# Differential attention: the transposed probabilities become the weights of the value matmuls

## The chip, the core and the metric

The kernel runs on one core of a Trainium2 chip. The metric is the device time of one execution in microseconds (us). The engines are TensorE (PE in the rows, PEld for its weight loads), VectorE (DVE), ScalarE (ACT), GpSimd (POOL) and SyncE (SP), each with its own instruction stream; semaphores order them. TensorE reads from SBUF and writes to PSUM, of which the kernel uses eight banks of 128 x 512 float32.

## The reference, cut to what matters

Four layers follow one another: differential attention, routed experts, cross attention, and a ternary FFN. Only the first is changed. Its core, for 4 batches, 16 heads, 512 queries, 512 keys, and heads 16 wide:

```python
s1 = jnp.einsum('bhqd,bhkd->bhqk', q1, k1) * SCALE + attn_mask
s2 = jnp.einsum('bhqd,bhkd->bhqk', q2, k2) * SCALE + attn_mask
attn = jax.nn.softmax(s1, axis=-1) - lam * jax.nn.softmax(s2, axis=-1)
out = jnp.einsum('bhqk,bhkd->bhqd', attn, v)
rms = jnp.sqrt(jnp.mean(out * out, axis=-1, keepdims=True) + EPS)
```

## The kernel before, in words

The attention layer is one loop over steps. A step `u` is one tile of 128 queries of one head, so 4 steps make a head, 64 steps (`UNITS`) a batch, and 256 steps the layer; the last batch has 32 more steps (`TAIL`) that only drain what is behind. Every engine runs the same loop, and each kind of work has a lag in steps, given by constants (L148). The order of each engine's instructions is therefore written out by hand.

In step u, TensorE does the two score matmuls of the tile (`scores`, L350; bf16, 96 rows deep, one for each of the two softmax maps). They go to four PSUM banks in rotation, so each waits (`masked`) until VectorE has read the scores of two steps earlier out of the same bank. It then does, where they are due, the value matmuls of a head (`values`), a transposition of 128 keys x 512 queries of the combined probabilities (`turn`, L359, head and tile of 11 steps earlier), the turning back of a head's output (`turn_out`, L376), and one of the batch's other products (`product`: the q and k projections L310, v L316, the output projection L328, and transpositions L305 and L322), at the steps that `PLAN` lists.

VectorE in step u first waits for both scores of the step (`ready`), then combines the two exponentials of the tile of 6 steps earlier (`combine`, L576), and reads each of the two score banks once, adding the mask and taking the maximum (`add_mask`, L558). It also inverts row sums and makes the coefficient of the second map once per head (L562, L567), and helps the projections with `split` (L521). ScalarE exponentiates (L454) and copies each transposed tile from PSUM to `attnT` (L462). GpSimd makes two bfloat16 parts of each projection (L280, L282), and SyncE's DMAs pack them and fetch the masks.

The value work of one head before: in a step that is the first of a head, four matmuls with `v` (128 keys x 32 columns, the head's 16 and 16 that follow) as weights and `attnT` (512 queries) moving. Each writes its own 32 partitions of bank 6 (`value_ps`), one for each block of 128 keys. VectorE copies the bank to `value_part` (L581) in the same step. Two steps later TensorE turns it back with four transpositions (L376), and VectorE adds the four key blocks with a reduction (L587, `gather`) and scales the result into `o_heads` (L593, `scale_gathered`).

Of the kernel before, what the change touches and what calls it, by code (L numbers as in the profile page):

```python
# [11 lines left out]
ALU = mybir.AluOpType  # L12
ACT = mybir.ActivationFunctionType
AX = mybir.AxisListType

P = 128
BATCH, SEQ, DIM = 4, 512, 256
TOK_TILES = SEQ // P
# [55 lines left out]
def diff_attention(nc, ctx_outer, T, A):  # L74
# [6 lines left out]
    with ExitStack() as ctx:  # L81
        def sb(name, shape, dt=F32):
            return ctx.enter_context(nc.sbuf_tensor("a_" + name, shape, dt))

        def sem(name):
# [22 lines left out]
        raw_w = prob[:, 1, 0:2, :, :]  # L108
        attn = sb("attn", [P, 2, TOK_TILES, SEQ])
        attnT = sb("attnT", [P, TOK_TILES + 2, SEQ])  # L110
        value_part = sb("value_part", [P, SEQ])

        v = sb("v", [P, TOK_TILES, DIM + DH])
        o_heads = sb("o_heads", [P, HEADS, TOK_TILES, DH])
# [7 lines left out]
        row_sum = sb("row_sum", [P, 2, MAPS, TOK_TILES])  # L122
        row_inv = sb("row_inv", [P, HEADS, MAPS, TOK_TILES])
        coef = sb("coef", [P, 2, TOK_TILES])
        o_sum = sb("o_sum", [P, TOK_TILES, DH])
        small = sb("small", [P, 3, HEADS * TOK_TILES])
        norm_now = sb("norm_now", [P, 3 * TOK_TILES])
        stats = sb("stats", [P, ALL_TILES, 6])
# [7 lines left out]

        names = ("x_in w_in w_ready rest_in small_in dve_setup act_setup zero_ready ctx_in mask_in0 mask_in1 "
                 "xn_ready in_turned in_copied qk_mm part1 part2 part3 packed0 packed1 v_mm v_copied "
                 "scores masked exp combined coef_ready rest_ready turned attnT_ready values value_copied out_turned gathered "
                 "ms_ready rms_ready on_ready on_turned oT_ready wo_mm x_added dve_own").split()  # L140


# [2 lines left out]
        START_BANKS = score_ps + turn_ps  # L145
        UNITS = HEADS * TOK_TILES

        COEF, COMBINE, TURN, COPY, VALUES, COPY_VALUES, TURN_OUT, GATHER = 5, 6, 11, 11, 16, 16, 18, 18  # L148
        OUT_SQUARES, OUT_ROOT, OUT_NORM, NEXT_XN = 14, 15, 16, 28


# [47 lines left out]
        def place(h, k):  # L199

            return k + TOK_TILES if k < 2 and h % 2 else k
# [4 lines left out]
        with nc.Block() as block:  # L206
# [89 lines left out]
            def _(pe):  # L296
# [65 lines left out]
                def values(b, h, w):  # L362

                    pe.wait_ge(S["attnT_ready"], b * UNITS + w + TOK_TILES)
                    if h == 0:
                        pe.wait_ge(S["v_copied"], b * 2 + w // UNITS * 2 + 2)
                    if not (isinstance(b, int) and b == 0 and w == 0):
                        pe.wait_ge(S["gathered"], b * HEADS + w // TOK_TILES)
                    for k in range(TOK_TILES):
                        mm = pe.matmul(value_ps[32 * k:32 * (k + 1), :], v[:, k, h * DH:h * DH + 32], attnT[:, place(h, k), :], start=True, stop=True)  # L370
                    mm.then_inc(S["values"], 1)

                def turn_out(b, w):
                    pe.wait_ge(S["value_copied"], b * HEADS + w // TOK_TILES + 1)
                    for q in range(TOK_TILES):
                        mm = pe.transpose(value_ps[:, q * P:(q + 1) * P], value_part[:, q * P:(q + 1) * P], ident[:, :])  # L376
                    mm.then_inc(S["out_turned"], 1)

                pe.wait_ge(S["zero_ready"], 1)

                def body(b, u, first, last, tail):
                    if not tail:
                        scores(b, u)
                    if (s := stage(u, VALUES, first, tail)) and s[1] == 0:
                        values(b, s[0], s[2])
                    if (s := stage(u, TURN, first, tail)):
                        turn(b, *s)
                    if (s := stage(u, TURN_OUT, first, tail)) and s[1] == 0:
                        turn_out(b, s[2])
                    for kind, i, o in planned(u, first, last) if not tail else []:  # L390
                        order = [p[1:] for p in plan(first, last)]
                        n = order.index((kind, i, o))
                        if n or not first:

                            before = order[n - 1] if n else ("qk", 5, 0)
                            pe.wait_ge(*released(*before[:2], b + before[2]))
                        product(kind, i, b + o)
                    if tail:
                        for at, kind, i, _ in PLAN:
                            if kind in ("turn_o", "out") and at + UNITS == u:  # L400
                                if (kind, i) == ("turn_o", 0):
                                    pe.wait_ge(*released("v", 1, b))
                                else:
                                    pe.wait_ge(*released(*{("turn_o", 1): ("turn_o", 0), ("out", 0): ("turn_o", 1), ("out", 1): ("out", 0)}[kind, i], b))
                                if (kind, i) == ("out", 0):
                                    pe.wait_ge(S["oT_ready"], b * 2 + 2)
                                product(kind, i, b)
# [75 lines left out]
            def _(dve):  # L483
# [92 lines left out]
                    dve.scalar_tensor_tensor(out=attn[:, h % 2, q, :], in0=prob[:, h % 2, q, 1, :], scalar=coef[:, h % 2, q:q + 1],  # L576
                                             in1=prob[:, h % 2, q, 0, :], op0=ALU.mult, op1=ALU.add).then_inc(S["combined"], 1)

                def copy_values(b, w):
                    dve.wait_ge(S["values"], b * HEADS + w // TOK_TILES + 1)  # L580
                    dve.tensor_copy(value_part[:, :], value_ps[:, :]).then_inc(S["value_copied"], 1)  # L581

                def gather(b, w):

                    own.wait()
                    dve.wait_ge(S["out_turned"], b * HEADS + w // TOK_TILES + 1)
                    dve.tensor_reduce(o_sum[:, :, :], value_ps[:, :].rearrange("p (q g d) -> p q d g", q=TOK_TILES, g=4)[:, :, 0:DH, :],  # L587
                                      AX.X, ALU.add).then_inc(S["gathered"], 1)

                def scale_gathered(b, h, w):  # L590

                    dve.wait_ge(S["gathered"], b * HEADS + w // TOK_TILES + 1)
                    own.done(dve.tensor_tensor(o_heads[:, h, :, :], o_sum[:, :, :],  # L593
                                               row_inv[:, h, 0, :].rearrange("p (q a) -> p q a", a=1).broadcast_to([P, TOK_TILES, DH]), ALU.mult))

                oh = o_heads[:, :, :, :].rearrange("p h q d -> p (h q) d")

                def squares():
                    own.wait()
                    own.done(dve.tensor_tensor(o_norm[:, :, :, :].rearrange("p q h d -> p (q h) d"), oh, oh, ALU.mult))  # L600
                    own.wait()
                    dve.tensor_reduce(small[:, 1, :], o_norm[:, :, :, :].rearrange("p q h d -> p (q h) d"), AX.X, ALU.add).then_inc(S["ms_ready"], 1)
# [12 lines left out]
                    dve.tensor_tensor(xq, job_ps[:, :], xq, ALU.add).then_inc(S["x_added"], 1)  # L615

                def body(b, u, first, last, tail):
                    mixed, sums, copied, out = (stage(u, lag, first, tail) for lag in (COMBINE, COEF, COPY_VALUES, GATHER))
                    copied = copied if copied and copied[1] == 0 else None
                    sums = sums if sums and sums[1] == 0 else None  # L620
                    out = out if out and out[1] == 0 else None
                    if sums:

                        dve.wait_ge(S["exp"], (b * UNITS + sums[2] + TOK_TILES) * MAPS)
                    if not tail:
                        ready(b, u)
                    if mixed:
                        combine(b, *mixed)
                    if copied:
                        copy_values(b, copied[2])  # L630
                    if sums:
                        invert_sums(sums[0])
                    if not tail:
                        add_mask(u, 0)
                    if sums:
                        coefficients(sums[0])
                    if out:
                        gather(b, out[2])
                    if not tail:
                        add_mask(u, 1)  # L640
                    if out:
                        scale_gathered(b, out[0], out[2])
                    if not first and (tail or u < UNITS):
                        c = b if tail else b - 1
                        at = u - UNITS if tail else u
                        if at == OUT_SQUARES:
                            squares()
                        if at == OUT_NORM:
                            rms_norm(c)
                        for when, kind, i, _ in PLAN:  # L650
                            if kind == "out" and at == when + 1:
                                add_out(i, c)
                    if not tail:
                        if u == NEXT_XN and not last:
                            if not first:
                                dve.wait_ge(S["on_turned"], b * 2)
                            normalise_x(b + 1)
                        for kind, i, o in planned(u, first, last, SPLIT_JOB):
                            if kind == "qk":
                                split(i, b + o)  # L660
# [12 lines left out]
                dve.wait_ge(S["x_added"], BATCH * 2)  # L673


DVE_A = HEADS + HEADS + 1 + 1 + 2

# [1166 lines left out]
```

## Time and profile before

| | us |
|---|---|
| median of three runs | 1768.64 |
| lowest and highest | 1768.34, 1772.31 |
| the profiled execution | 1769.62 |
| its span, first to last instruction | 1767.6 |

The first 15 of the 40 slices of the span are the attention layer. In them VectorE is busy at 9 tenths or more nearly throughout, TensorE at 7 to 8, ScalarE at 8, and the granted TensorE clock is between 7 and 9 tenths of its full 2.4 GHz. A span of a matmul in the rows has a modelled end, so a group's span is a little longer than the time after which the next can start.

### The profile page before, as it was taken

Reading aid. Unit: us, or ns where it says so; the run is one execution under the profiler, and the core shown is the slowest. Engines: PE = TensorE matmul, PEld = TensorE weight load, DVE = VectorE, ACT = ScalarE, POOL = GpSimd, SP = SyncE. Lnnn points to the kernel's source line nnn. Section 1 sums busy time; section 2 is a strip of 40 time slices with the busy share of each in tenths; the row PEclk is TensorE's granted clock in tenths of the full one; section 3 lists DMA queues with packets and bytes.
Section 4 is the critical chain, followed back from the end, with each engine's and each line's share of the span. In section 5 each row is a group of like instructions: output and inputs, shape, how many; then the busy total and the mean of one; then the engine's idle time right before and its main releaser. Section 6 shows DMA issues by size and latency. Waiting matters only on the chain. (4 is left out here: it accounts for less than half of the span.)

```text
span 1767.6 us, 21285 instructions
## 1 busy us (share of the span) xinstructions
PE 1327.8 (75%) x6125; PEld 709.0 (40%) x6126; DVE 1317.3 (75%) x2641; ACT 855.7 (48%) x1820; POOL 448.1 (25%) x279
## 2 busy tenths in 40 slices
PE   4778887778878774389995888988898898845332
PEld 1334354344434433379993322522532252232111
DVE  3999999999999996423334798079349718957996
ACT  3888888788988992111211233133123214317440
POOL 3202200310120000300003066057126406714451
PEclk8999889998998997589997999999999999975556
DMA  6767633753474322931115000000000000010001
GB/s 190 199 180 218 174 109 118 185 158 123 131 199 123 119 96 69 351 116 36 36 36 166 11 1 12 0 1 1 12 0 0 0 0 0 0 49 1 0 0 48
DMA packets 101332, 144.31 MB, mean 82 GB/s; under 512 B 8368, under 2 KB 63872, under 8 KB 100864
## 3 DMA queue, kind: packets, MB, share of 16 engines
q1 hardware_dynamic: 95808, 135.49, 25.4%
q0 software_dynamic: 1984, 4.72, 0.9%
q10 hardware_dynamic: 3456, 3.15, 0.5%
q8 instruction: 32, 0.52, 0.1%
q14 instruction: 52, 0.43, 0.1%
HBM read 107.41 MB, written 10.75 MB: 67 GB/s over the span
## 5 line engine op out<-in xcount | busy, mean ns | idle before, releaser
L454 ACT ACTIVATE a_prob<-a_prob,a_neg_max 128x512 f32<-128x512 f32 x512 | 366.7, 718 | 58.3 <-DVE a_neg_max L558 51.1
L558 DVE CUSTOM_DVE_ANT_0 a_prob<-a_bank,a_mask 128x512 f32<-128x512 f32 x512 | 336.7, 677 | 5.3 <-PE a_bank L350 5.3
L350 PE MATMUL a_bank<-a_k_packed,a_q_packed 96*128 96x512 bf16 x512 | 193.6, 412 | 130.8 <-DVE a_neg_max L558 116.3
L1309 ACT ACTIVATE c_prob<-c_scores 128x1024 f32<-128x1024 f32 x128 | 130.3, 1024 | 252.2 <-PE c_scores L1221 252.2
L1410 DVE TENSOR_SCALAR c_prob<-c_prob 128x1024 f32<-128x1024 f32 x128 | 198.9, 1608 | 16.8 <-ACT c_prob L1309 14.8
L576 DVE SCALAR_TENSOR_TENSOR a_attn<-a_prob,a_coef 128x512 f32<-128x512 f32 x256 | 202.8, 792 | 7.1 <-PE a_bank L359 3.4
L1169 POOL TENSOR_TENSOR c_key_sum<-c_key_sum,c_prob 128x1024 f32<-128x1024 f32 x64 | 168.7, 2635 | 64.2 <-DVE c_prob L1410 59.9
L1230 PE MATMUL c_values<-c_prob,c_v 128*64 128x512 f32 x512 | 142.9, 646 | 48.9 <-DVE c_oT L1391 48.9
L359 PE MATMUL a_bank<-ident,a_attn 128*128 128x128 f32 x1024 | 171.0, 293 | 9.2 <-ACT a_attnT L462 9.1
L359 PEld LDWEIGHTS a_bank<-ident,a_attn 128*128 128x128 f32 x1024 | 130.7, 150 | 94.3 <-ACT a_attnT L462 45.5
L280 POOL TENSOR_TENSOR a_part<-a_rest,a_v 128x512 bf16<-128x512 f32 x32 | 45.5, 1423 | 440.9 <-DVE a_rest L521 440.9
L462 ACT COPY a_attnT<-a_bank 128x512 f32<-128x512 f32 x256 | 145.1, 568 | 10.5 <-PE a_bank L359 8.3
L350 PEld LDWEIGHTS a_bank<-a_k_packed,a_q_packed 96*128 96x128 bf16 x512 | 51.4, 101 | 244.5 <-DVE a_neg_max L558 216.6
L1221 PE MATMUL c_scores<-c_qT,c_kT 64*128 64x512 f32 x512 | 145.5, 650 | 5.2 <-DVE c_qT L1384 3.3
L1169 POOL TENSOR_TENSOR c_key_sum<-c_prob 128x1024 f32<-128x1024 f32 x32 | 77.0, 2408 | 275.0 <-DVE c_prob L1410 275.0
L1389 DVE RECIPROCAL c_recip<-c_sums 128x512 f32<-128x512 f32 x32 | 107.1, 3348 | 8.3 <-PE c_sums L1254 8.3
L454 ACT ACTIVATION_READ_ACCUMULATOR a_prob<-a_prob,a_neg_max 128x1 f32 x512 | 96.8, 189 | 0.0
L925 ACT ACTIVATE b_hiddenT<-b_bank,b_b_t 128x128 f32<-128x128 f32 x96 | 27.4, 369 | 138.4 <-PE b_bank L878 138.4
L878 PE MATMUL b_bank<-b_x_slotsT,b_w 128*128 128x128 f32 x768 | 90.6, 280 | 1.3 <-ACT b_x_slotsT L915 1.3
L878 PEld LDWEIGHTS b_bank<-b_x_slotsT,b_w 128*128 128x128 f32 x768 | 90.4, 197 | 2.2 <-issue 1.7
L1230 PEld LDWEIGHTS c_values<-c_prob,c_v 128*64 128x64 f32 x512 | 29.0, 141 | 148.6 <-issue 106.7
L887 PE MATMUL b_bank<-b_w_all,b_hiddenT 128*128 x384 | 84.9, 379 | 0.0
(251 smaller groups left out, 2000.5 us busy)
## 6 DMA issues: line engine op xcount, KB each, us to landing
a_mask<-in_mask_Bx16xSxS_ff_dram SPq DMA_DIRECT2D x64, 1024.0 KB, 5.4
b_w_all<-in_L_ffn_W_dram SPq DMA_DIRECT2D x16, 1024.0 KB, 14.2
a_k_packed<-a_part SPq DMA_DIRECT2D x96, 128.0 KB, 4.4
a_q_packed<-a_part SPq DMA_DIRECT2D x96, 128.0 KB, 5.4
x_sorted<-zeros SPq DMA_DIRECT2D x26, 128.0 KB, 5.6
b_x_slots<-x_sorted SPq DMA_DIRECT2D x26, 128.0 KB, 2.1
b_y_sorted<-b_y_slots ACTq DMA_DIRECT2D x24, 128.0 KB, 1.7
a_oT<-in_ctx_dram SPq DMA_DIRECT2D x4, 512.0 KB, 4.1
```

The costliest lines, as they stand in the source:

```text
L350: pe.matmul(score_ps[n % 4][:, :], q_packed[:, hm, q * P:(q + 1) * P], k_packed[:, hm, :], start=True, stop=True).then_inc(S["scores"], 1)
L359: mm = pe.transpose(turn_ps[w % 2][:, q * P:(q + 1) * P], attn[:, h % 2, q, k * P:(k + 1) * P], ident[:, :])
L454: act.activation(tile, tile, ACT.Exp, bias=neg_max[:, h % 2, q, m:m + 1], scale=-1.0, accum_out=row_sum[:, h % 2, m, q:q + 1]).then_inc(S[ ...
L462: act.copy(attnT[:, place(h, k), :], turn_ps[w % 2][:, :]).then_inc(S["attnT_ready"], 1)
L558: dve.tensor_tensor_reduce(prob[:, h % 2, q, m, :], score_ps[(u * MAPS + m) % 4][:, :], mask[:, h % 2, q, :], -1.0, 3.0e38, ALU.add, ALU.m ...
L576: dve.scalar_tensor_tensor(out=attn[:, h % 2, q, :], in0=prob[:, h % 2, q, 1, :], scalar=coef[:, h % 2, q:q + 1], in1=prob[:, h % 2, q, 0, ...
L878: mm = pe.matmul(psum[2 + 2 * r + f // 4][:, (f % 4) * P:(f % 4 + 1) * P], w1[:, r, k * FF + f * P:k * FF + (f + 1) * P], x_slotsT[:, r, k ...
L1169: s = pool.tensor_tensor(acc, begin, prob[:, p % 2, k, :, :], ALU.add)
L1221: mm = pe.matmul(score_ps[:, 2 * (k % 2) + m, :], kT[rows, p, k * P:(k + 1) * P], qT[rows, p, :], start=True, stop=True)
L1230: mm = pe.matmul(value_ps[m * HD:(m + 1) * HD, g % 2, :], v[:, k, (2 * g + m) * HD:(2 * g + m + 1) * HD], prob[:, g % 2, k, m, :], start=k ...
L1309: act.activation(prob[:, p % 2, k, :, :], score_ps[:, 2 * (k % 2):2 * (k % 2) + 2, :], ACT.Exp).then_inc(S["exp"], 1)
L1410: dve.tensor_scalar(tile, tile, LOW, HIGH, ALU.max, ALU.min).then_inc(S["clipped"], 1)
```

## The change

The value matmuls swap their operands. For each of the four query tiles and four key blocks, 128 x 128 of `attnT` are now the weights and the head's 16 columns of `v` move. The four key blocks add up in PSUM, so a head's output stands in bank 6 as 128 queries x (4 tiles x 16), in the orientation that `o_heads` wants. The copy, the four transpositions back and the reduction are gone; VectorE scales straight out of PSUM, one step after the value matmuls instead of two. The wait of `squares` is now on the count of `gathered`.

```diff
-        COEF, COMBINE, TURN, COPY, VALUES, COPY_VALUES, TURN_OUT, GATHER = 5, 6, 11, 11, 16, 16, 18, 18
+        COEF, COMBINE, TURN, COPY, VALUES, GATHER = 5, 6, 11, 11, 16, 17
@@ TensorE
-                    for k in range(TOK_TILES):
-                        mm = pe.matmul(value_ps[32 * k:32 * (k + 1), :], v[:, k, h * DH:h * DH + 32], attnT[:, place(h, k), :], start=True, stop=True)
+                    for q in range(TOK_TILES):
+                        for k in range(TOK_TILES):
+                            mm = pe.matmul(value_ps[:, q * DH:(q + 1) * DH], attnT[:, place(h, k), q * P:(q + 1) * P], v[:, k, h * DH:(h + 1) * DH],
+                                           start=k == 0, stop=k == TOK_TILES - 1)
                     mm.then_inc(S["values"], 1)
-
-                def turn_out(b, w):
-                    pe.wait_ge(S["value_copied"], b * HEADS + w // TOK_TILES + 1)
-                    for q in range(TOK_TILES):
-                        mm = pe.transpose(value_ps[:, q * P:(q + 1) * P], value_part[:, q * P:(q + 1) * P], ident[:, :])
-                    mm.then_inc(S["out_turned"], 1)
@@ VectorE
-                def copy_values(b, w):
+                def gather(b, h, w):
+
                     dve.wait_ge(S["values"], b * HEADS + w // TOK_TILES + 1)
-                    dve.tensor_copy(value_part[:, :], value_ps[:, :]).then_inc(S["value_copied"], 1)
-
-                def gather(b, w):
-
-                    own.wait()
-                    dve.wait_ge(S["out_turned"], b * HEADS + w // TOK_TILES + 1)
-                    dve.tensor_reduce(o_sum[:, :, :], value_ps[:, :].rearrange("p (q g d) -> p q d g", q=TOK_TILES, g=4)[:, :, 0:DH, :],
-                                      AX.X, ALU.add).then_inc(S["gathered"], 1)
-
-                def scale_gathered(b, h, w):
-
-                    dve.wait_ge(S["gathered"], b * HEADS + w // TOK_TILES + 1)
-                    own.done(dve.tensor_tensor(o_heads[:, h, :, :], o_sum[:, :, :],
-                                               row_inv[:, h, 0, :].rearrange("p (q a) -> p q a", a=1).broadcast_to([P, TOK_TILES, DH]), ALU.mult))
+                    dve.tensor_tensor(o_heads[:, h, :, :], value_ps[:, 0:TOK_TILES * DH].rearrange("p (q d) -> p q d", d=DH),
+                                      row_inv[:, h, 0, :].rearrange("p (q a) -> p q a", a=1).broadcast_to([P, TOK_TILES, DH]), ALU.mult
+                                      ).then_inc(S["gathered"], 1)
 
-                def squares():
-                    own.wait()
+                def squares(c):
+                    dve.wait_ge(S["gathered"], (c + 1) * HEADS)
```

TensorE's order around the value matmuls of one head, before. Bank 6 is `value_ps`; `a_q_packed` and `a_k_packed` are the score operands; x4 is a count of equal instructions in a row.

```order
L350 MATMUL a_bank<-a_k_packed,a_q_packed 128x512 x2
L370 MATMUL a_bank<-a_attnT,a_v 32x512 x4
L359 MATMUL a_bank<-ident,a_attn 128x128 x4
L350 MATMUL a_bank<-a_k_packed,a_q_packed 128x512 x2
L359 MATMUL a_bank<-ident,a_attn 128x128 x4
L350 MATMUL a_bank<-a_k_packed,a_q_packed 128x512 x2
L359 MATMUL a_bank<-ident,a_attn 128x128 x4
L376 MATMUL a_bank<-ident,a_value_part 128x128 x4
```

The same place in the changed kernel, whose lines are two less for the same code up to there.

```order
L348 MATMUL a_bank<-a_k_packed,a_q_packed 128x512 x2
L369 MATMUL a_bank<-a_v,a_attnT 128x16 x16
L357 MATMUL a_bank<-ident,a_attn 128x128 x4
L348 MATMUL a_bank<-a_k_packed,a_q_packed 128x512 x2
L357 MATMUL a_bank<-ident,a_attn 128x128 x4
L348 MATMUL a_bank<-a_k_packed,a_q_packed 128x512 x2
L357 MATMUL a_bank<-ident,a_attn 128x128 x4
```

Sixteen value matmuls stand where four stood, between the scores of one step and those of the next; the four transpositions two steps later are gone.

VectorE's order before, in the step of a head's values and the first part of the next.

```order
L576 SCALAR_TENSOR_TENSOR a_attn<-a_prob,a_coef 128x512
L581 COPY a_value_part<-a_bank 128x512
L558 ISA a_prob,a_neg_max<-a_bank,a_mask 128x512
L558 ISA a_neg_max 128x1
L558 ISA a_prob,a_neg_max<-a_bank,a_mask 128x512
L558 ISA a_neg_max 128x1
L576 SCALAR_TENSOR_TENSOR a_attn<-a_prob,a_coef 128x512
L562 RECIPROCAL a_row_inv<-a_row_sum 128x8
```

VectorE's order in the changed kernel, from the same combination to the end of the next step, where the scaling now stands.

```order
L568 SCALAR_TENSOR_TENSOR a_attn<-a_prob,a_coef 128x512
L550 ISA a_prob,a_neg_max<-a_bank,a_mask 128x512
L550 ISA a_neg_max 128x1
L550 ISA a_prob,a_neg_max<-a_bank,a_mask 128x512
L550 ISA a_neg_max 128x1
L568 SCALAR_TENSOR_TENSOR a_attn<-a_prob,a_coef 128x512
L554 RECIPROCAL a_row_inv<-a_row_sum 128x8
L550 ISA a_prob,a_neg_max<-a_bank,a_mask 128x512
L550 ISA a_neg_max 128x1
L559 SCALAR_TENSOR_TENSOR a_coef<-a_row_sum,a_neg_lam,a_row_inv 128x4
L550 ISA a_prob,a_neg_max<-a_bank,a_mask 128x512
L574 TENSOR_TENSOR a_o_heads<-a_bank,a_row_inv 128x64
```

The copy of the bank is gone from the first step, and the scaling stands one step after it, reading the bank itself.

## Rows read from the trace of the kernel before

**Rows 1.** The page: busy time by engine, then in 40 slices of the span.

```profile
PE 1327.8 (75%) x6125; PEld 709.0 (40%) x6126; DVE 1317.3 (75%) x2641; ACT 855.7 (48%) x1820; POOL 448.1 (25%) x279
...
PE   4778887778878774389995888988898898845332
...
DVE  3999999999999996423334798079349718957996
```

**Rows 2.** Windows: start:end, length, busy us (x instructions) by engine, granted clock, DMA.

```profile
35.40:664.30 628.90, 495.48 (x2530) 262.44 (x2529) 612.12 (x1647) 537.73 (x1333) 78.23 (x60) 0.92 0.52 151
```

**Rows 3.** Waits of TensorE in 35.4 to 664.3 us: total, times, longest.

```profile
PE a_bank L350 <- DVE a_neg_max L558: 116.3, 227, 1.9
```

**Rows 4.** Timeline of VectorE around one head's values: start us, us, engine, line.

```profile
297.59 0.23 DVE L593 TENSOR_TENSOR a_o_heads<-a_o_sum,a_row_inv 128x64 f32<-128x64 f32 x1
297.73 0.76 DVE L576 SCALAR_TENSOR_TENSOR a_attn<-a_prob,a_coef 128x512 f32<-128x512 f32 x1
...
300.27 0.70 DVE L581 COPY a_value_part<-a_bank 128x512 f32<-128x512 f32 x1
300.87 0.69 DVE L558 CUSTOM_DVE_ANT_0 a_prob<-a_bank,a_mask 128x512 f32<-128x512 f32 x1
...
302.09 0.76 DVE L576 SCALAR_TENSOR_TENSOR a_attn<-a_prob,a_coef 128x512 f32<-128x512 f32 x1
```

**Rows 5.** Timeline of VectorE at the reduction of the head before.

```profile
296.65 0.43 DVE L587 TENSOR_REDUCE a_o_sum<-a_bank 128x64 f32<-128x256 f32 x1
296.98 0.69 DVE L558 CUSTOM_DVE_ANT_0 a_prob<-a_bank,a_mask 128x512 f32<-128x512 f32 x1
```

**Rows 6.** Timeline of TensorE around the same head's values.

```profile
297.74 0.39 PE L350 MATMUL a_bank<-a_k_packed,a_q_packed 96*128 96x512 bf16 x1 [0.55 <-DVE a_neg_max L558]
298.06 1.06 PE L370 MATMUL a_bank<-a_attnT,a_v 128*32 128x512 f32 x8
299.06 0.66 PE L359 MATMUL a_bank<-ident,a_attn 128*128 128x128 f32 x4
299.55 0.60 PE L350 MATMUL a_bank<-a_k_packed,a_q_packed 96*128 96x512 bf16 x2
```

**Rows 7.** Timeline of TensorE at another head, and the window it lies in.

```profile
272.63 1.12 PE L359 MATMUL a_bank<-ident,a_attn 128*128 128x128 f32 x4
273.54 1.06 PE L350 MATMUL a_bank<-a_k_packed,a_q_packed 96*128 96x512 bf16 x2
...
271.50:274.70 3.20, 3.20 (x16) 1.54 (x9) 3.20 (x8) 2.60 (x7) 0.00 (x0) 0.50 0.21 38
```

**Rows 8.** Timeline of TensorE at the router matmuls, then float32 matmuls of the experts.

```profile
704.29 3.65 PE L848 MATMUL b_bank<-ident,b_xn 128*128 128x128 f32 x16 [9.99 <-DVE b_xn L704]
707.73 2.13 PE L838 MATMUL b_bank<-b_router,b_w 128*128 128x8 f32 x16
709.72 1.07 PE L848 MATMUL b_bank<-ident,b_xn 128*128 128x128 f32 x8
710.62 2.42 PE L838 MATMUL b_bank<-b_router,b_w 128*128 128x8 f32 x16
712.89 1.95 PE L848 MATMUL b_bank<-ident,b_xn 128*128 128x128 f32 x8
714.63 6.83 PE L838 MATMUL b_bank<-b_router,b_w 128*128 128x8 f32 x32
...
835.78 4.41 PE L878 MATMUL b_bank<-b_x_slotsT,b_w 128*128 128x128 f32 x38
```

**Rows 9.** Windows over the router's stretch; the clock is the third number from the right.

```profile
704.40:707.70 3.30, 3.30 (x16) 3.30 (x17) 3.30 (x12) 1.75 (x3) 0.00 (x0) 0.50 1.12 357
708.40:711.60 3.20, 3.20 (x31) 3.20 (x31) 0.00 (x0) 1.24 (x3) 0.00 (x0) 1.00 1.03 410
711.80:721.00 9.20, 9.20 (x46) 9.20 (x45) 0.00 (x0) 2.46 (x3) 0.00 (x0) 0.50 1.03 410
```

**Rows 10.** Timeline of TensorE in the drain after the last step.

```profile
671.78 1.06 PE L370 MATMUL a_bank<-a_attnT,a_v 128*32 128x512 f32 x8 [0.59 <-DVE a_o_sum L587]
...
675.88 1.06 PE L370 MATMUL a_bank<-a_attnT,a_v 128*32 128x512 f32 x8 [0.68 <-DVE a_o_sum L587]
```

More of the change, by code:

```diff
@@ L110, in diff_attention @@
         attnT = sb("attnT", [P, TOK_TILES + 2, SEQ])
-        value_part = sb("value_part", [P, SEQ])
         v = sb("v", [P, TOK_TILES, DIM + DH])
@@ L124, in diff_attention @@
         coef = sb("coef", [P, 2, TOK_TILES])
-        o_sum = sb("o_sum", [P, TOK_TILES, DH])
         small = sb("small", [P, 3, HEADS * TOK_TILES])
@@ L138, in diff_attention @@
                  "xn_ready in_turned in_copied qk_mm part1 part2 part3 packed0 packed1 v_mm v_copied "
-                 "scores masked exp combined coef_ready rest_ready turned attnT_ready values value_copied out_turned gathered "
+                 "scores masked exp combined coef_ready rest_ready turned attnT_ready values gathered "
                  "ms_ready rms_ready on_ready on_turned oT_ready wo_mm x_added dve_own").split()
@@ L387, in body @@
                         turn(b, *s)
-                    if (s := stage(u, TURN_OUT, first, tail)) and s[1] == 0:
-                        turn_out(b, s[2])
                     for kind, i, o in planned(u, first, last) if not tail else []:
@@ L617, in body @@
                 def body(b, u, first, last, tail):
-                    mixed, sums, copied, out = (stage(u, lag, first, tail) for lag in (COMBINE, COEF, COPY_VALUES, GATHER))
-                    copied = copied if copied and copied[1] == 0 else None
+                    mixed, sums, out = (stage(u, lag, first, tail) for lag in (COMBINE, COEF, GATHER))
                     sums = sums if sums and sums[1] == 0 else None
@@ L628, in body @@
                         combine(b, *mixed)
-                    if copied:
-                        copy_values(b, copied[2])
                     if sums:
@@ L636, in body @@
                         coefficients(sums[0])
-                    if out:
-                        gather(b, out[2])
                     if not tail:
@@ L641, in body @@
                     if out:
-                        scale_gathered(b, out[0], out[2])
+                        gather(b, out[0], out[2])
                     if not first and (tail or u < UNITS):
@@ L646, in body @@
                         if at == OUT_SQUARES:
-                            squares()
+                            squares(c)
                         if at == OUT_NORM:
@@ L673, in _ @@
                 dve.wait_ge(S["x_added"], BATCH * 2)
-DVE_A = HEADS + HEADS + 1 + 1 + 2
+DVE_A = HEADS + 1 + 1 + 2
 EXPERTS = 8
```

## The prediction, made before the changed kernel was run

> **What bounds the kernel now.** I read the page first, its slices next, then the windows, then the timeline around one head. The page's totals hide the matter: TensorE and VectorE are both busy for 75% of the span, but in the slices of the attention layer VectorE stands at 9 and TensorE at 7 or 8 [rows 1]. The window from the first mask addition to the last score says it in one row: of 628.9 us VectorE is busy 612.1, TensorE 495.5 and ScalarE 537.7, at a mean granted clock of 0.92 [rows 2]. That is 628.9 / 64 = 9.83 us for each of the 64 heads. The waits give the direction: TensorE sat 116.3 us at its score matmuls until VectorE had emptied a bank [rows 3]. So VectorE is the bound, and TensorE is not far behind: its idle time in the whole layer is 628.9 - 495.5 = 133.4 us.
>
> How far TensorE can fall behind matters as much. Scores go to four banks, two for each step. The second score of a values step starts at 297.74, released by the mask addition that ended at 297.59 [rows 4, 6]. From 297.59 VectorE has two steps of work for which the scores are already there or just coming; it begins the step after them at 302.09 [rows 4]. That is 4.50 us in which TensorE must do the rest of its step and the next pair of scores, or VectorE stands still.
>
> **What the change removes.** Counted from start to start, the copy costs VectorE 300.87 - 300.27 = 0.60 us [rows 4], and the reduction 296.98 - 296.65 = 0.33 [rows 5]. The scaling stays, at 297.73 - 297.59 = 0.14 [rows 4], one step later and out of PSUM; no row has this read, the dearest neighbour is the reduction out of PSUM at 0.33, so its surplus is 0 to 0.19 us per head. I take 0, since the output has the same shape, and keep 64 x 0.19 = 12 us for the upper end; below 0 it cannot help, since 0.14 was all it cost. VectorE's work per head falls by 0.93 us, so its pace would be 9.83 - 0.93 = 8.90 us, and 60 us would be won if nothing else were late. ScalarE's 537.7 / 64 = 8.4 us would still be under that [rows 2]. On TensorE the four values matmuls go, 299.06 - 298.06 = 1.00 us [rows 6], and four transpositions, which at the rate of those in rows 6 (299.06 to 299.55) take 0.49.
>
> **What it adds.** A float32 matmul shows as two records each with its own 128-column weight load: the router's 32 matmuls are 64 records, 16 + 16 + 32 [rows 8]. So 16 matmuls are 32 records. Two rows price one. At a clock of 1.00, 38 records of the experts' matmul (128 columns moving) take 4.41 us; less one record's 0.28 us, over 37 gaps, that is 0.112 us [rows 8]. At 0.50, 32 router records with 8 columns moving take 6.83 us, 0.213 each [rows 8, 9]. The few moving columns do not make a record cheaper at that clock: it is twice the price of 128 columns at the full one. The router's first 16 records, 2.13 us over both clocks, say the same. So a head's values take 32 x 0.112 = 3.58 us at 2.4 GHz, and 32 x 0.213 = 6.82 at 1.2, instead of 1.49 for both groups before. Even at 2.4 GHz this adds 64 x 2.09 = 134 us of work to an engine that had 133 us idle.
>
> **Which clock.** This decides the size. At the router TensorE was busy without a gap from 704.4 to 721.0. During 16 transpositions (704.3 on) the clock was 0.50 and then it rose to 1.00; it held from 708.4 to 711.6, with 8 transpositions and the router's matmuls, and it was 0.50 again from 711.8 to 721.0, while the matmuls with 8 columns went on [rows 8, 9]. So a stream with few moving columns, however busy, did not keep the clock. The new values move 16 columns for 128 loaded, and last longer than the 3.2 us for which the router had 2.4 GHz. I expect a head's values to begin at 2.4 GHz mostly, as the layer stands at 0.92, and the clock to fall during them or right behind them; the transpositions and scores that follow are dense and bring it back.
>
> The Trainium skill, "TensorE: Matmul & The Clock Gate", Part 4, says of transpositions that the full clock does not engage for them, since they do not count as busy in the same way. The rows above disagree for these float32 ones, as 16 of them in a row were followed by 1.00. By the page the layer, with half of its other records transpositions, would run at 1.2 GHz throughout, which is rival C below.
>
> **The sum.** With the copy gone and the scaling moved one step on, VectorE's cover is 4.50 - 0.60 - 0.14 = 3.76 us. TensorE's chain from the same release is: 298.06 - 297.59 = 0.47 to the values' start, the values, then turn and pair of scores. These take 300.15 - 299.06 = 1.09 at 2.4 GHz (the pair starts at 299.55 and lasts 0.60) [rows 6], and at a window clock of 0.50, 273.54 - 272.63 + 1.06 = 1.97 [rows 7]. Three kinds of head:
> - values at 2.4 GHz, clock lower behind them: 0.47 + 3.58 + 1.97 = 6.02, a stall of 2.26, a head of 11.16 us;
> - the clock falls midway, values of (3.58 + 6.82) / 2 = 5.20: chain 7.64, stall 3.88, head 12.78;
> - values wholly at 1.2: chain 9.26, stall 5.50, head 14.40.
>
> I weigh them 0.6, 0.3 and 0.1, a choice, since the clock was 1.00 for some nine tenths of the layer and 5.20 is only a midpoint: 6.70 + 3.83 + 1.44 = 11.97 us, 2.14 more than 9.83, over 64 heads +137 us. Heads in which a projection also stands between the values and the next scores would add, and a stall that ends early would take away; I leave both out. The drain is no cover: there the values come every 675.88 - 671.78 = 4.10 us [rows 10], and four transpositions, their copies and the new values are at least 2 us more, like the heads before. The sum is against the profiled execution: 1769.62 + 137 = 1906.6 us, and its own time is 1.0 above the median of 1768.64, so about 1905. Own range 1830 (all heads of the first kind give 1769.6 + 85 = 1855, less a third of the stalls for cover not counted) to 1980 (the weights 0.2, 0.5, 0.3 give 1991).
>
> **Rivals.**
> A, the clock holds at 2.4 GHz through the values. For it: 0.92 in the layer. Against it: the router [rows 9]. Chain 0.47 + 3.58 + 1.09 = 5.14, stall 1.38, head 10.28, +29 us: about 1797. Still slower.
> B, the other side: the value loads hide behind the idle of TensorE and VectorE's saving comes through. Mechanism: 16 columns moving let a weight load start sooner than 128 do, so that a record at 2.4 GHz costs under the limit. The limit is a chain of 3.76, values of 3.76 - 0.47 - 1.09 = 2.20 us, 0.069 per record. For it: the old values' weight loads of 32 columns stood close together, eight records in 1.06 us [rows 6]. Against it: 0.213 for 8 columns at half the clock, which is 0.107 at the full one. At or below 0.069 it gives -60 us: 1710. Between 0.069 and 0.107 it crosses zero when the stall equals the 0.93 saved: values of 3.13 us, 0.098 per record.
> C, the clock stays at 1.2 GHz nearly all through: heads of 14.40, +292 us: 2062. For it: TensorE's mix loses its fullest matmuls. Against it: rows 9, where dense transpositions raised the clock.
> D, the change shifts the load without effect, as the numbers nearly cancel at 2.4 GHz with a little more lead than I count: within 5 us of before. It needs a stall of 0.93, 0.45 less than in A.
>
> **Chances.** Forecast 0.72; A 0.09; B 0.09; C 0.06; D 0.04. What this kernel's measurement tells from no change is about 0.3%, 5 us. So faster by more: 0.09 from B. Within: D and a little of A, 0.05. Slower: 0.86. The range 1790 to 1980 holds the forecast's own cases and most of A; it leaves out B, C, D and the edges, some 0.2.
>
> **What the changed profile would show.** The values as 32 records of TensorE per head, 3.6 us long at 1.00 and up to 6.8 at 0.50. The layer's mean clock down from 0.92 to 0.7 or 0.8. VectorE's share in the layer down from 97% to some 75%, with about 3 us of idle per head just before the step behind the values, ended by the score matmul. TensorE's wait at scores well under 116 us. VectorE without the copy and the reduction, its busy time 60 us less or more than that. Later layers as before. Wrong would be: a record of 0.07 us or less (then B), no idle of VectorE behind the values, a clock still at 0.9 (then A).

## The result: slower by 8.75%, and the profile after

The changed kernel takes 1923.58 us in the median of four runs (1918.01 to 1924.96), the kernel before 1768.49. The ratio is 1.0875, with a 95% interval of 1.0846 to 1.0903. The forecast was 1905, its range 1790 to 1980. The profiled execution of the changed kernel has a span of 1923.2 us, 155.6 more than before.

The first view is the page of the changed kernel: busy time by engine, and its slices.

```profile
PE 1573.1 (82%) x7402; PEld 1028.5 (53%) x7406; DVE 1266.0 (66%) x2513; ACT 850.1 (44%) x1820; POOL 447.7 (23%) x279
...
PE   4899999989999999963999878898899889874332
...
DVE  4878777767777776534333368916935944968996
...
PEclk8878777777777776655899989999999999996566
```

Set beside [rows 1], TensorE and VectorE have changed places in the attention layer: TensorE is now at 8 or 9 tenths, VectorE mostly at 7. Before, the clock in the slices of the layer stood at 8 or 9 tenths (the text ahead of the prediction says 7 to 9); now it is mostly at 7. VectorE's total fell by 51.3 us, TensorE's rose by 245.3.

The windows over the layer, first mask addition to last, and over the drain behind it. The numbers are start:end, length, busy us (x instructions) of TensorE, its weight loads, VectorE, ScalarE and GpSimd, then granted clock and DMA:

```profile
35.90:804.10 768.20, 717.83 (x3738) 558.20 (x3736) 563.72 (x1527) 531.89 (x1332) 78.06 (x60) 0.76 0.43 124
804.10:840.00 35.90, 30.97 (x150) 29.18 (x149) 8.43 (x16) 8.82 (x17) 0.00 (x0) 0.53 0.00 0
```

The first row answers to [rows 2]. The layer went from 628.9 to 768.2 us, from 9.83 to 12.00 us per head, and the granted clock from 0.92 to 0.76. VectorE works 563.7 us of it and stands still for 204.5, or 3.2 us per head. Its waits in that window say for what (the columns are total, times, longest):

```profile
DVE a_attn L568 <- PE a_bank L348: 163.4, 56, 7.9
DVE a_attn L568 <- PE a_bank L357: 26.3, 34, 2.4
```

L568 is the combination that opens a step, behind the wait for the step's scores (L348). The 56 waits on the scores are 2.9 us each in the mean, about one for each head. The opposite wait, of TensorE's scores for VectorE, fell from the 116.3 us of [rows 3] to 40.4:

```profile
PE a_bank L348 <- DVE a_neg_max L550: 40.4, 96, 1.6
```

The timelines of TensorE and VectorE at one head, whose values lie wholly at half clock (the window row stands last). It is the extreme case, one of three such heads in the layer:

```profile
410.18 1.03 PE L348 MATMUL a_bank<-a_k_packed,a_q_packed 96*128 96x512 bf16 x2 [3.71 <-issue]
411.00 6.90 PE L369 MATMUL a_bank<-a_v,a_attnT 128*128 128x16 f32 x32
417.74 1.09 PE L357 MATMUL a_bank<-ident,a_attn 128*128 128x128 f32 x4
418.63 1.06 PE L348 MATMUL a_bank<-a_k_packed,a_q_packed 96*128 96x512 bf16 x2
...
419.73 0.75 DVE L568 SCALAR_TENSOR_TENSOR a_attn<-a_prob,a_coef 128x512 f32<-128x512 f32 x1 [6.51 <-PE a_bank L348]
...
411.00:418.00 7.00, 7.00 (x35) 7.00 (x34) 1.97 (x5) 0.82 (x4) 0.00 (x0) 0.50 0.79 223
```

TensorE goes without a gap through 32 records, the transposition and the pair of scores, which end at 418.63 + 1.06 = 419.69. VectorE starts 0.04 us later, after 6.51 us of standing still. This is the chain of the prediction. A head whose values are at full clock looks like this (the last row is the start of the next head's block):

```profile
300.29 3.64 PE L369 MATMUL a_bank<-a_v,a_attnT 128*128 128x16 f32 x32
303.78 0.72 PE L357 MATMUL a_bank<-ident,a_attn 128*128 128x128 f32 x4
304.29 1.06 PE L348 MATMUL a_bank<-a_k_packed,a_q_packed 96*128 96x512 bf16 x2
...
309.83 0.60 PE L357 MATMUL a_bank<-ident,a_attn 128*128 128x128 f32 x4
310.27 0.60 PE L348 MATMUL a_bank<-a_k_packed,a_q_packed 96*128 96x512 bf16 x2
310.70 0.51 PE L369 MATMUL a_bank<-a_v,a_attnT 128*128 128x16 f32 x4
```

Its values take 3.64 us, and the next head's begin 10.41 us after their start. Behind this block VectorE has residual and normalization work of a batch to do, so it stands still for less than in most heads. The clock falls right behind the block: the pair at 304.29 takes 1.06 us, the price that [rows 7] show at half clock. It is back before the next block: the pair at 310.27 takes 0.60 us, as in [rows 6].

### The profile page after: what moved, and what is told of

Read it like the earlier page. It is cut to its first block and busy times, and to the rows that moved or that the text cites. A ratio compares the mean times of both kernels' runs of the same rounds, so it can differ in the third digit from the quotient of the medians.

```text
span 1923.2 us, 23644 instructions
## 1 busy us (share of the span) xinstructions
PE 1573.1 (82%) x7402; PEld 1028.5 (53%) x7406; DVE 1266.0 (66%) x2513; ACT 850.1 (44%) x1820; POOL 447.7 (23%) x279
## 5 line engine op out<-in xcount | busy, mean ns | idle before, releaser
L568 DVE SCALAR_TENSOR_TENSOR a_attn<-a_prob,a_coef 128x512 f32<-128x512 f32 x256 | 206.4, 807 | 195.0 <-PE a_bank L348 163.4
L369 PEld LDWEIGHTS a_bank<-a_v,a_attnT 128*128 128x128 f32 x2048 | 300.2, 234 | 6.3 <-ACT a_attnT L454 2.0
L369 PE MATMUL a_bank<-a_v,a_attnT 128*128 128x16 f32 x2048 | 298.5, 295 | 1.2 <-ACT a_attnT L454 1.2
L348 PE MATMUL a_bank<-a_k_packed,a_q_packed 96*128 96x512 bf16 x512 | 206.7, 473 | 56.2 <-DVE a_neg_max L550 40.4
L357 PE MATMUL a_bank<-ident,a_attn 128*128 128x128 f32 x1024 | 215.9, 351 | 0.8 <-ACT a_attnT L454 0.8
L357 PEld LDWEIGHTS a_bank<-ident,a_attn 128*128 128x128 f32 x1024 | 179.1, 194 | 59.5 <-issue 39.9
L348 PEld LDWEIGHTS a_bank<-a_k_packed,a_q_packed 96*128 96x128 bf16 x512 | 60.2, 118 | 125.2 <-DVE a_neg_max L550 80.4
L1198 PEld LDWEIGHTS c_scores<-c_qT,c_kT 64*128 64x128 f32 x512 | 39.9, 188 | 110.7 <-issue 75.7
```

What stands on the lines that cost most here:

```text
L348: pe.matmul(score_ps[n % 4][:, :], q_packed[:, hm, q * P:(q + 1) * P], k_packed[:, hm, :], start=True, stop=True).then_inc(S["scores"], 1)
L357: mm = pe.transpose(turn_ps[w % 2][:, q * P:(q + 1) * P], attn[:, h % 2, q, k * P:(k + 1) * P], ident[:, :])
L369: mm = pe.matmul(value_ps[:, q * DH:(q + 1) * DH], attnT[:, place(h, k), q * P:(q + 1) * P], v[:, k, h * DH:(h + 1) * DH], start=k == 0, s ...
L1198: mm = pe.matmul(score_ps[:, 2 * (k % 2) + m, :], kT[rows, p, k * P:(k + 1) * P], qT[rows, p, :], start=True, stop=True)
```

## The experiments

Each edit below is made to the changed kernel, except in `bf_before`, where it is made to the kernel before. Each ran against the kernel before on the same chip; ratios are to that kernel. Its median was 1765.91 to 1768.49 us in the four sessions, so differences between runs of two sessions are good to 2 or 3 us. The theory: VectorE's saving is real, but 32 weight loads per head in front of the scores outlast VectorE's cover, and they take the clock down because few columns move for each load. The rivals: the clock falls for another reason; VectorE's own work or the place of its scaling is the bound; only the amount of TensorE's work counts.

**More columns moving, the same number of loads (v128).** The head's 16 columns are among the 128 that move; VectorE's scaling reads those 16 and not the rest of the bank.

```diff
-mm = pe.matmul(value_ps[:, q * DH:(q + 1) * DH], attnT[:, place(h, k), q * P:(q + 1) * P], v[:, k, h * DH:(h + 1) * DH],
+mm = pe.matmul(value_ps[:, q * 128:(q + 1) * 128], attnT[:, place(h, k), q * P:(q + 1) * P], v[:, k, min(h * DH, 144):min(h * DH, 144) + 128],
```

> 128 columns of v move instead of 16 (the head's 16 among them), into 128 columns of the bank for each query tile; as many weight loads, in the same place. Theory 1 (32 weight loads of 0.112 us at 2.4 GHz in front of the scores, plus a clock that falls because few columns move): a record stays at 0.112 us, the values stay near 3.6 us in every head, the granted clock of the layer goes back to 0.9 or more, a head costs about 10.3 us instead of 12.0, and the whole about 1815 us. Rival 2 (the clock falls for another reason, such as the loads themselves or the waiting behind them): clock stays near 0.76 in the layer and the time near 1920. Rival 3 (the moving columns are what a record costs): records get dearer and the time rises above 1924.

Measured: 1794.86 us, ratio 1.0156 (1.0139 to 1.0173). The window over the layer, and one line of TensorE's timeline in its drain:

```profile
35.20:688.00 652.80, 573.91 (x3727) 441.91 (x3726) 559.06 (x1523) 525.51 (x1330) 78.36 (x60) 0.96 0.51 146
...
699.12 3.84 PE L369 MATMUL a_bank<-a_v,a_attnT 128*128 128x128 f32 x32
```

The clock went from 0.76 to 0.96 and the head from 12.0 to 10.2 us. The expectation's total of 1815 was 20 us too high; its own 10.3 us per head makes 1769 + 64 x 0.47 = 1799. A block of 32 records takes 3.84 us with eight times the columns, against 3.64, so the moving columns are nearly free beside the load. Of the 155 us lost, about 129 hang on the clock (1923.58 - 1794.86), and 29 remain (1794.86 against 1766.16 of the kernel before in that session). Of these 29 the layer accounts for 652.8 - 628.9 = 23.9. So the swap still loses when the clock is nearly full, by about what the prediction's rival A worked out (+29), for the reason it gave: the block is longer than the cover.

**A copy put back on VectorE (copyback).** In the values' step VectorE copies 128 x 512 out of a score bank into a tile that nobody reads.

```diff
+if not tail and (n := stage(u, VALUES, first, tail)) and n[1] == 0:
+    dve.tensor_copy(value_part[:, :], score_ps[u * MAPS % 4][:, :])
```

> The changed kernel with a copy of 128x512 from a PSUM bank put back on VectorE in the values' step, once per head (its result is not used). Theory 1 (VectorE stands still behind the values anyway, so what it does there is free): no more than 10 us slower than the changed kernel, about 1925 to 1934. Rival (VectorE is still the bound, and its work per head decides): 64 x 0.60 = 38 us slower, 1962.

Measured: 1925.67 us, ratio 1.0891 (1.0865 to 1.0917), against 1.0875 (1.0846 to 1.0903) without the copy; the intervals overlap. The layer's window:

```profile
34.50:806.10 771.60, 718.14 (x3731) 556.39 (x3729) 597.35 (x1583) 532.40 (x1330) 78.26 (x60) 0.76 0.43 123
```

VectorE is busy 597.4 us instead of 563.7, and the layer is 3 us longer. Work on VectorE at this place is free, so taking such work away wins nothing as long as the block of value matmuls is what VectorE waits for.

**A quarter of the value matmuls (quarter, quarter128).** Both leave out three of the four key blocks, `for k in range(1)`, so their output is not the layer's; the second also moves 128 columns.

> Leaves work out: only the first of four key blocks is multiplied, 4 value matmuls per head instead of 16 (8 records instead of 32). Theory 1: the values take 0.9 us at 2.4 GHz and 1.7 at 1.2, inside the cover of 3.76 us; VectorE paces the layer at 8.9 to 9.1 us per head, so about 1705 to 1725 us, faster than the kernel before by the copy and the reduction. Rival (VectorE gained nothing by losing copy and reduction, or its scaling out of PSUM costs what they did): near 1769 or above.

Measured: 1741.15 us, ratio 0.984 (0.9799 to 0.9882). It is faster than before, so the saving on VectorE exists, but the expected 1705 to 1725 was missed by 16 us. The next run asked whether that was the clock.

> Leaves work out as the run named quarter does (one of four key blocks), but with 128 columns of v moving. The quarter run missed its expectation by 16 us: 1741 instead of 1705 to 1725, at a layer clock of 0.82. Theory 1 (those 16 us were the clock falling when the fullest matmuls went): the layer's clock is above 0.85 and the time 1715 to 1735. Rival (something else holds VectorE, such as its own waits or ScalarE): 1738 to 1745 as before.

Measured: 1724.70 us, ratio 0.9764 (0.9746 to 0.9781). The layer's windows of the two kernels, `quarter` first:

```profile
34.40:640.40 606.00, 496.10 (x2283) 318.79 (x2282) 560.03 (x1523) 528.47 (x1330) 78.25 (x60) 0.82 0.53 156
```

```profile
34.30:622.80 588.50, 465.34 (x2286) 298.60 (x2284) 559.09 (x1525) 525.63 (x1330) 78.21 (x60) 0.90 0.55 161
```

The clock rose from 0.82 to 0.90 and 16 us came back, as much as was missed. It also gives the real size of the saving. Even with a short block a head takes 588.5 / 64 = 9.20 us, 0.3 more than the 8.90 that the prediction took for VectorE's pace.

**The scaling one step later (gather18).** `GATHER` is 18 instead of 17.

> The changed kernel with VectorE's scaling out of the bank one step later, as far behind the values as the reduction stood before. Theory 1: the scaling is not what waits in the layer, so the layer is the same within 10 us, total 1915 to 1935. Rival (the scaling, one step behind the values, makes VectorE wait for them): 1 to 3 us per head less, 1730 to 1860.

Measured: 1927.90 us (two runs), ratio 1.0911 (1.0889 to 1.0933), no better than the changed kernel. The place of the scaling is not the cause.

**The block divided over three steps (spread16, spread128).** The 16 matmuls go in order of key block, `start` is given once per head, and the first part comes one step earlier.

```diff
-COEF, COMBINE, TURN, COPY, VALUES, GATHER = 5, 6, 11, 11, 16, 17
+COEF, COMBINE, TURN, COPY, VALUES, GATHER = 5, 6, 11, 11, 15, 17
...
+pairs = [(k, q) for k in range(TOK_TILES) for q in range(TOK_TILES)][(0, 5, 10)[part]:(5, 10, 16)[part]]
+pe.wait_ge(S["attnT_ready"], b * UNITS + w + 2 + part)
...
+               start=k == 0 and q == 0, stop=k == TOK_TILES - 1 and q == TOK_TILES - 1)
```

> The 16 value matmuls of a head go by key block over three steps, 5, 5 and 6 of them (10, 10 and 12 records), 16 columns moving as in the changed kernel. Theory 1 (the loss is the block in front of the scores, which is longer than the cover of 3.76 us, plus the clock): each part takes 1.1 to 1.4 us at 2.4 GHz and 2.1 to 2.6 at 1.2, so the stall behind the block goes at 2.4 GHz, but the load on TensorE and the thin columns stay: clock 0.75 to 0.85, a head of 10 to 11.3 us, total 1795 to 1875. Rival (only the amount of TensorE's work counts, not where it stands): as the changed kernel, 1915 to 1930.

Measured: 1847.63 us, ratio 1.0472 (1.0434 to 1.051): 76 us less than the block, with the same matmuls. So it is not only the amount of TensorE's work that counts. But the amount comes next: in the layer's window below TensorE is busy for 650.3 of 688.4 us, at a clock of 0.80. The next run asks what a higher clock gives back:

> Both: the matmuls over three steps and 128 columns moving. Theory 1: clock 0.93 or more and no block in front of the scores; TensorE needs about 9.0 us per head, VectorE 8.75, so a head takes 9.1 to 9.5 us and the whole 1735 to 1765, at or below the kernel before. Rival (TensorE's work is the bound by its amount): as the run named v128, 1790 to 1797.

Measured: 1744.48 us, ratio 0.9882 (0.9861 to 0.9904). The windows over the layer, `spread16` first, and one part of a head in TensorE's timeline of `spread128`:

```profile
34.40:722.80 688.40, 650.30 (x3724) 516.99 (x3723) 564.36 (x1525) 531.93 (x1329) 78.27 (x60) 0.80 0.48 138
```

```profile
34.30:637.80 603.50, 553.73 (x3736) 442.81 (x3735) 560.83 (x1523) 527.22 (x1330) 78.19 (x60) 0.97 0.55 158
...
583.85 1.50 PE L369 MATMUL a_bank<-a_v,a_attnT 128*128 128x128 f32 x12
```

This version computes the same float32 products as the changed kernel and beats both kernels, the one before by 1.2%: at a clock of 0.97, with parts of 10 to 12 records (12 take 1.50 us), VectorE is busy for 560.8 of 603.5 us. It keeps a part of what the change was able to give.

**Cheap weight loads (bf_block, bf_before, bf128).** The transposed probabilities and `v` are bfloat16 tiles; ScalarE's copies out of PSUM convert them. This lowers the precision of the value products.

```diff
-attnT = sb("attnT", [P, TOK_TILES + 2, SEQ])
+attnT = sb("attnT", [P, TOK_TILES + 2, SEQ], BF16)
-v = sb("v", [P, TOK_TILES, DIM + DH])
+v = sb("v", [P, TOK_TILES, DIM + DH], BF16)
```

Two small float32 buffers that lay inside these tiles get tiles of their own; these lines are not shown.

> The transposed probabilities and v are kept in bfloat16 (a lower precision of the value products), the 16 value matmuls stand in one block as in the changed kernel, 16 columns moving. Theory 1 (the price is the float32 weight load, two records of 0.112 us each): one record per matmul, 16 records of 0.06 to 0.11 us, a block of 1.0 to 1.8 us, inside the cover; the clock still falls at times: 1705 to 1750. Rival (the price of a small matmul is fixed per instruction, whatever its type): 16 matmuls in 3.6 us, 1900 or more.

Measured: 1727.19 us, ratio 0.9783 (0.9763 to 0.9803). TensorE's timeline at a block at full clock and at one at half clock (four transpositions take 1.09 us behind it, as in [rows 7]), and the layer's window:

```profile
590.61 0.55 PE L372 MATMUL a_bank<-a_v,a_attnT 128*128 128x16 bf16 x16
...
606.53 0.62 PE L372 MATMUL a_bank<-a_v,a_attnT 128*128 128x16 bf16 x16
607.00 1.09 PE L360 MATMUL a_bank<-ident,a_attn 128*128 128x128 f32 x4
...
34.10:623.00 588.90, 465.32 (x2774) 271.03 (x2772) 559.01 (x1525) 524.37 (x1330) 78.18 (x60) 0.83 0.55 161
```

One record per matmul, and 16 of them in 0.55 us, where float32 needs 32 in 3.64. Half as many records and a shorter one each both go into this; the run does not part them further than that. The block was 1.0 to 1.8 us in the expectation; it is a third to a half of that. With it, the block fits into the cover, and the swap wins 39 us. The clock is 0.83 and hardly matters any more, since TensorE has slack.

The Trainium skill, "TensorE: Matmul & The Clock Gate", section "Weight-path perf modes — Fast Weight Load (FWL) and DoubleRow", says that weights of 128 columns load fast when they are not float32. These rows agree in direction, 0.55 us against 3.64 for a head, with half as many records.

> The kernel before with the transposed probabilities and v in bfloat16 and nothing else: value blocks, copy, turning back and reduction as before. Theory 1 (the gain of bf_block comes from the swap, once its weight loads are cheap; VectorE's 0.93 us per head is what is won): VectorE's work is as before, so 1755 to 1775. Rival (bfloat16 by itself, not the swap, makes bf_block fast): 1720 to 1735.

Measured: 1767.44 us over ten runs, ratio 0.9997 (0.9984 to 1.0011). The layer's window:

```profile
34.80:666.00 631.20, 488.98 (x2282) 276.70 (x2280) 610.61 (x1645) 536.45 (x1330) 78.22 (x60) 0.86 0.51 150
```

The type alone gives nothing; the swap gives the gain, once its loads are cheap. The clock is 0.86 here and 0.92 in the kernel before, and the time is the same: a lower clock costs nothing where VectorE is the bound, busy for 610.6 of 631.2 us.

> bf_block with 128 columns of v moving. Theory 1 (the block is inside the cover, so the clock matters only in the heads where a projection stands there too): the layer's clock rises above 0.83 and the time is 1712 to 1727, up to 15 us less than bf_block. Rival (128 bfloat16 columns cost more than the weight load): 1727 to 1740.

Measured: 1719.98 us, ratio 0.9743 (0.9717 to 0.9768), inside the expected 1712 to 1727. It has the lowest median of all, but its interval still meets that of `bf_block` (0.9763 to 0.9803). Its layer is 580.0 us at a clock of 0.91. Below the window stands a block of one head at half clock:

```profile
35.10:615.10 580.00, 456.19 (x2774) 285.72 (x2772) 558.51 (x1525) 524.45 (x1330) 78.24 (x60) 0.91 0.57 163
...
590.47 1.91 PE L372 MATMUL a_bank<-a_v,a_attnT 128*128 128x128 bf16 x16
592.18 1.06 PE L360 MATMUL a_bank<-ident,a_attn 128*128 128x128 f32 x4
```

Here VectorE is again the bound, at 96% of the layer, and a head takes 9.06 us. In bfloat16 the 128 columns are not free: at half clock the block of `bf_block` took 0.62 us with 16 columns, this one takes 1.91. Both fit into the cover.

## Why the prediction came out, step by step

- **Price of a record**: 0.112 us at 2.4 GHz and 0.213 at 1.2 were right. The block is 3.64 and 6.90 us in the lines above, for 3.58 and 6.82. The 16 columns cost as much as the router's 8 at half clock, and nearly as much as 128 at full clock (3.84 us in v128).
- **The cover and the chain**: right in mechanism. The order of events at 419.69 and 419.73 is the chain itself, and copyback and spread16 show it from both sides. VectorE's idle time is 3.2 us per head, but 0.26 of it was there before (628.9 - 612.1 over 64), so 2.9 were added where the prediction had a weighted 3.07.
- **The clock**: it fell to 0.76, in the foretold band of 0.7 to 0.8. That thin columns are the cause was an inference from the router; v128 tests it, and there the clock is 0.96 with the same loads in the same place. Three more pairs of runs differ in the same way: 0.82 and 0.90 (quarter), 0.80 and 0.97 (spread), 0.83 and 0.91 (bfloat16).
- **The three kinds of head**: the prices were nearly right and the weights were not. Of the 60 blocks of values that end in the layer, 21 stand at a clock of 1.00 from their first record to their last, 36 saw it fall on the way or begin low, and 3 stand wholly at 0.50. The next head's values begin 10.8, 12.8 and 14.2 us later in the mean, where the prediction had 11.16, 12.78 and 14.40. So the weights 0.6, 0.3 and 0.1 should have been 0.35, 0.60 and 0.05, and the prediction's own prices would then give 12.29 us. All values together are busy for 298.5 us (the row below), 4.66 us per head, where the chosen weights make 4.39.
- **64 heads in one layer**: this term hid the other error. The prediction put 2.14 us on each of 64 heads. The layer's window holds the values of only 60 heads; those of the last four come in the drain. Over the 60 it is 139.3 / 60 = 2.32 us. So the agreement of 768.2 / 64 = 12.00 with 11.97 is luck: by the forecast's own 2.14 for 60 heads the layer would have grown by 128 us, and it grew by 139.
- **The drain**: "at least 2 us more" per head was too low. Before, the values came every 4.10 us [rows 10]; now the last ones come every 829.0 - 818.6 = 10.3 us, and the last three blocks are wholly at half clock (lines below). From the last mask addition to the last scaling it takes 32.1 us (804.1 to 836.2), where it took 14.9 (664.3 to 679.2). The layer explains 139 of the 155.6 us, and the drain nearly all of the other 16. The 11 us too few in the layer and the 9 too few in the drain are the 18 or so by which 1905 fell short of 1923.6.
- **VectorE's relief**: its busy time was to fall by 60 us or more; it fell by 51.3 on the page and by 48.4 in the layer. The scaling out of PSUM was rightly given no surplus: its median is 0.219 us, and it was 0.220 before.
- **VectorE's pace without stalls**: the prediction took 8.90 us. The shortest layers with little blocking gave 9.20 (quarter128) and 9.06 (bf128), so about 40 to 50 us of the 60 are to be had. A part of the difference is again the count of heads, 0.93 us for 60 of them and not for 64. Which wait takes the rest was not isolated.
- **The ends of the range**: two sums were slips. The weights 0.2, 0.5 and 0.3 give 1969 us, or 1981 with the 12 us kept for the scaling, and not 1991; and 1855 less a third of the stalls (2.26 us on 64 heads) is 1807, not 1830. The measured time lies well inside either way.

The group of the value matmuls on the page of the changed kernel, then TensorE's timeline in its drain:

```profile
L369 PE MATMUL a_bank<-a_v,a_attnT 128*128 128x16 f32 x2048 | 298.5, 295 | 1.2 <-ACT a_attnT L454 1.2
...
818.64 6.92 PE L369 MATMUL a_bank<-a_v,a_attnT 128*128 128x16 f32 x32
825.40 2.89 PE L357 MATMUL a_bank<-ident,a_attn 128*128 128x128 f32 x12
828.96 7.01 PE L369 MATMUL a_bank<-a_v,a_attnT 128*128 128x16 f32 x32 [0.67 <-ACT a_attnT L454]
```

Rival B needed 0.069 us or less per record, a block of 2.20 us; float32 never came near it. The bfloat16 block of 0.55 us did, with the gain that B worked out in kind: 39 to 48 us of its 60. Rival C did not happen: the clock came back between the blocks, among the transpositions and scores (the rows at 309.83 and 310.27 above), and the layer's mean stayed at 0.76.

## What to carry to other kernels

Before the bulk operand of a small matmul is made its weights, count the weight loads: in float32 each matmul here costs two loads of 0.112 us at full clock, with 16 columns moving as with 128, and VectorE's relief has to be larger than what that does to the chain that feeds it. Where such matmuls must be, divide them so that each part is shorter than the lead of the engine that waits, and let as many columns move as the load hides; here that turned a loss of 155 us into a gain of 21. In bfloat16 the load hides far fewer columns, and whether widening paid there is not clear of the noise. A lower type for the weights does more than both, if its precision is allowed.

## What the runs showed of the hardware that was not expected

- Moving eight times as many columns, most of them thrown away, made the kernel faster by 129 us, 20 more than the expectation had, with the granted clock going from 0.76 to 0.96, at 0.2 us per block of 32 records.
- A bfloat16 weight load of 128 columns with 16 columns moving repeats every 0.025 us: 16 records in 0.55 us, less the 0.169 of one record, over 15 gaps. In float32 it is 0.112. The expectation had 0.06 to 0.11. At half clock 16 of them take 0.62 us, so the clock hardly changes it, while it doubles the float32 record.
